# Graph layer, edge stage: the message stays in PSUM, its rounding follows the silu, its low part is made in mid slot

## The chip, the cores and the metric

One core of one Trainium2 chip. The metric is the device time of one execution, in microseconds, lower is better; before the change it is 2055.34 us (median of 3, 2055.14 to 2057.98).

## The reference

A graph layer over 3,125 nodes and 103,125 edges sorted by target, width 256, and then a feed-forward layer on selected nodes. The stage that matters computes one message for each edge and sums the messages by node:

```python
hi, hj = h[ei], h[ej]
x = jnp.concatenate((hi, hj, d2), axis=-1)
msg = jax.nn.silu(x @ mW1 + mb1)
msg = _layer_norm(msg, ln_g, ln_b)
msg = jax.nn.silu(msg @ mW2 + mb2)
agg = jax.ops.segment_sum(msg, ei, num_segments=h.shape[0])
```

All in float32; `ei` is `dst`, `ej` is `src`.

## The kernel before

A first stage sorts the edges into tiles of 128 that touch one block of 125 nodes, and makes tables of the node terms. The edge stage handles two tiles (a pair) in one slot of a software pipeline: 429 pairs, loops of six slots, each engine with its own fixed order of work. In slot t, GpSimd gathers the source rows of pair t; TensorE does the first matmul for pair t-2, the sum by node for t-17, the transposes for t-11 and the second matmul for t-13; ScalarE does the silu of the second matmul for t-15, the normalisation for t-10, the rounding of the message (`high`) for t-15, the copy of the transposes for t-12 and the first silu for t-4; VectorE adds the sums of t-18 to `agg`, makes the one-hots for t-1 and t-15, the hidden sum for t-2, the statistics for t-4 and the remainder of the message (`low`) for t-15. The message is split in two because the sum by node runs on the rounded fp32r type, in two parts. Buffers are few (`ps2` has two, `high` and `low` three), and semaphores couple the engines slot by slot. Every third slot has five small operations for the variance on VectorE, a root on GpSimd (L989) and a shift on VectorE (L1189), for which the normalisation waits. A node stage follows.

Of the kernel before, what the change touches and what calls it, by code (L numbers as in the profile page):

```python
# [10 lines left out]
ALU = mybir.AluOpType  # L11
# [46 lines left out]
def build(nc, io):  # L58
# [17 lines left out]
    with ExitStack() as whole:  # L76
# [802 lines left out]
        with ExitStack() as ctx:  # L879
# [11 lines left out]
            act1 = sb("act1", [P, RING, 2, D], F32)  # L891
            normed = sb("normed", [P, 2, 2, D], F32)
            nT = sb("nT", [P, 2, 2, 2, P], F32)
            msg = rec_rest[:, 0:6 * D].rearrange("p (k n d) -> p k n d", k=3, n=2)
            high = sb("high", [P, 3, 2, D], F32R)
            low = sb("low", [P, 3, 2, D], F32R)
            spare = rec_rest[:, 6 * D + P + 12:6 * D + P + 12 + 132]
# [47 lines left out]
            def has(t, lag):  # L945

                return not isinstance(t, int) or 0 <= t - lag < PAIRS
# [69 lines left out]
            @block.scalar  # L1017
            def _(act):

                def slot(t, d, j):  # L1020
                    if has(t, 15):
                        act.wait_ge(s_second, t - 14)
                        need(act, s_sum, t - 17)
                        nc.scalar.activation(msg[:, (j - 15) % 3, :, :], ps2[:, (j - 15) % 2, :, :], ACT.Silu).then_inc(s_msg, 1)  # L1024
                    if has(t, 10):
                        g = (j - 10) // 3
                        act.wait_ge(s_rstd, 2 * d + g + 1)
                        need(act, s_nx, t - 11)
                        for n in range(2):
                            k = 2 * ((j - 10) % 3) + n  # L1030
                            ins = nc.scalar.activation(normed[:, (j - 10) % 2, n, 0:D - 1], act1[:, (j - 10) % RING, n, 0:D - 1],  # L1031
                                                       ACT.Identity, scale=rstd_e[:, g % 2, k:k + 1],
                                                       bias=shift[:, g % 2, k:k + 1])
                        ins.then_inc(s_norm, 1)
                    if has(t, 15):
                        act.wait_ge(s_msg, t - 14)
                        nc.scalar.activation(high[:, (j - 15) % 3, :, :], msg[:, (j - 15) % 3, :, :], ACT.Copy).then_inc(s_high, 1)  # L1037
                    if has(t, 12):
                        act.wait_ge(s_nx, t - 11)
                        need(act, s_second, t - 13)  # L1040
                        nc.scalar.activation(nT[:, (j - 12) % 2, :, :, :], psM[:, (j - 12) % 2, :, :, :], ACT.Copy).then_inc(s_nT, 1)  # L1041
                    if has(t, 4):
                        act.wait_ge(s_hid, t - 3)
                        need(act, s_norm, t - 9)
                        nc.scalar.activation(act1[:, (j - 4) % RING, :, :], g_rows[:, (j - 4) % RING, :, :],  # L1045
                                             ACT.Silu).then_inc(s_act1, 1)

                def body(d):
                    for j in range(RING):
                        slot(d * RING + j, d, j)  # L1050

                def bc(v):
                    return v.rearrange("(a n) -> a n", a=1)

                todo = [(wts[0][:, :, :], uW1.rearrange("(k p) n -> p k n", p=P)),
                        (wts[1][:, :, :], uW2.rearrange("(k p) n -> p k n", p=P)),
                        (wts[2][:, :], ub1.rearrange("(k p) -> p k", p=P)),
                        (wts[3][:, :], bc(ub2).broadcast_to([P, D])),
                        (wts[4][:, :], wr.rearrange("n a -> a n").broadcast_to([P, D])),
                        (wts[5][:, :], bc(br).broadcast_to([P, 1]))]  # L1060

                filling(body)
                for to, frm in todo:
                    act.dma_start(to, frm, allow_slow_non_contiguous=True).then_inc(s_late, 16)
                act.dma_start(x_sb[:, :, :], x_v).then_inc(s_xin, 16)
                with act.Fori(PEEL, DG) as d:
                    body(d)
                draining(body)
                act.wait_ge(s_late, 16 * len(todo))
                act.wait_ge(s_xin, 16)  # L1070

            @block.tensor
            def _(pe):
                regs = [pe.alloc_register(f"pe_block{n}") for n in range(RING)]

                def prepare(d):

                    lo = d * RING - 2
                    n0, n1 = 0, RING
                    if isinstance(lo, int):  # L1080
                        n0, n1 = max(-lo, 0), min(n1, PAIRS - lo)
                    if n1 > n0:
                        pe.reg_load(regs[n0:n1], pair_block[0:1, bass.ds(lo + n0, n1 - n0)])

                def slot(t, d, j):
                    if has(t, 2):
                        k = (j - 2) % RING
                        if k % 3 == 0:
                            pe.wait_ge(s_ew_in[k // 3], 16 * (d + 1 if j >= 2 else d))
                        pe.wait_ge(s_ohT, t - 1)  # L1090
                        need(pe, s_hid, t - 3)
                        b = pe.snap(regs[j], min_val=0, max_val=BLOCKS - 1)
                        for n in range(2):
                            for part in range(2):
                                rows = a_sb[:, bass.ds(b, 1), part, :].rearrange("p a n -> p (a n)")
                                mm = pe.matmul(psH[:, j % 2, n, :], ohT[:, k, n, :], rows,  # L1096
                                               start=(part == 0), stop=(part == 1))
                        mm.then_inc(s_first, 1)
                    if has(t, 17):
                        k = (j - 17) % 3  # L1100
                        pe.wait_ge(s_low, t - 16)
                        pe.wait_ge(s_ohf, t - 16)
                        need(pe, s_agg, t - 18)
                        to = psG[0:NB, (j - 17) % 2, 0:D]
                        for n in range(2):
                            pe.matmul(to, ohf[:, k, n, :], high[:, k, n, :], start=(n == 0), stop=False)  # L1106
                            mm = pe.matmul(to, ohf[:, k, n, :], low[:, k, n, :], start=False, stop=(n == 1))  # L1107
                        mm.then_inc(s_sum, 1)
                    if has(t, 11):
                        if isinstance(t, int) and t == 11:  # L1110
                            pe.wait_ge(s_one, 1)
                        pe.wait_ge(s_norm, t - 10)
                        need(pe, s_nT, t - 12)
                        for n in range(2):
                            for q in range(2):
                                mm = pe.transpose(psM[:, (j - 11) % 2, n, q, :], normed[:, (j - 11) % 2, n, q * P:(q + 1) * P],  # L1116
                                                  identf[:, :])
                        mm.then_inc(s_nx, 1)
                    if has(t, 13):
                        pe.wait_ge(s_nT, t - 12)  # L1120
                        need(pe, s_msg, t - 14)
                        for n in range(2):
                            for q in range(2):
                                mm = pe.matmul(ps2[:, (j - 13) % 2, n, :], nT[:, (j - 13) % 2, n, q, :], w2g[:, q, :],  # L1124
                                               start=(q == 0), stop=(q == 1))
                        mm.then_inc(s_second, 1)

                def body(d):
                    prepare(d)
                    for j in range(RING):  # L1130
                        slot(d * RING + j, d, j)

                filling(body)
                with pe.Fori(PEEL, DG) as d:
                    body(d)
                draining(body)

            @block.vector
            def _(dve):
# [52 lines left out]
                def slot(t, d, j):  # L1192
# [13 lines left out]
                    if has(t, 15):  # L1206
                        need(dve, s_sum, t - 17)
                        V.tensor_tensor(ohf[:, (j - 15) % 3, :, :], nodes.unsqueeze(1).broadcast_to([P, 2, NB]),  # L1208
                                        loc_e[:, bass.ds(2 * t - 30, 2)].unsqueeze(2).broadcast_to([P, 2, NB]),
                                        ALU.is_equal).then_inc(s_ohf, 1)  # L1210
                    variance(t, d, j, 5)
                    shifts(t, d, j)
                    if has(t, 2):
# [5 lines left out]
                    if has(t, 4):  # L1219
# [3 lines left out]
                            ins = V.bn_stats(stat[:, q // 3, 2 * (q % 3) + n, :, :].rearrange("p h w -> p (h w)"),  # L1223
                                             act1[:, q, n, :])
                        ins.then_inc(s_bn, 1)
                    if has(t, 15):
                        dve.wait_ge(s_high, t - 14)
                        k = (j - 15) % 3
                        V.tensor_tensor(low[:, k, :, :], msg[:, k, :, :], high[:, k, :, :], ALU.subtract).then_inc(s_low, 1)  # L1229

                def body(d):
                    prepare(d)
# [359 lines left out]
```

## Time and profile before

| What | Value |
|---|---|
| Time, median of 3 | 2055.34 us |
| Profiled execution: its time, its span | 2057.45 us, 2055.7 us |
| Busy over the span: TensorE, VectorE, ScalarE, GpSimd | 88%, 88%, 77%, 67% |
| TensorE clock granted over the span | 0.955 of full speed |
| silu to `msg` (L1024), from PSUM | 588 ns each |
| rounding to `high` (L1037), from SBUF | 622 ns each |
| copy to `nT` (L1041), from PSUM | 582 ns each |
| first silu (L1045) | 623 ns each |
| `low` (L1229), from two SBUF tiles | 680 ns each |
| hidden sum (L1217), one source in PSUM | 683 ns each |
| addition to `agg` (L1156), one-hots (L1203, L1208) | 413, 371, 408 ns each |
| statistics (L1223) | 411 ns each, two a slot |

The durations are the means of single instructions. Instructions of one engine overlap a little, so a row of starts tells the engine's real pace better than a sum of durations. The ends of matmuls are modelled.

### The profile page before, as it was taken

How to read it: one execution, taken by the hardware profiler on the slowest of the kernel's cores; microseconds unless marked ns; L12 is line 12 of the kernel's file. 1: busy time of each engine (PE TensorE's matmuls, PEld its weight loads, DVE VectorE, ACT ScalarE, POOL GpSimd, SP SyncE). 2: the span in 40 equal slices, each digit the busy share in tenths (PEclk: the TensorE clock that was granted, in tenths of full speed). 3: DMA queues.
4: the chain of work that ended last, by engine and by line, in shares of the span. 5: the costliest groups of instructions: out<-in, count | busy, mean ns of one | idle time of the engine just before them, and what ended most of it. 6: DMA issues, size and time to landing. Idle time of an engine off the chain costs nothing. (4 is left out here: it accounts for less than half of the span.)

```text
span 2055.7 us, 47339 instructions
## 1 busy us (share of the span) xinstructions
PE 1813.1 (88%) x11549; PEld 1589.1 (77%) x11550; DVE 1803.1 (88%) x4660; ACT 1584.7 (77%) x3326; POOL 1373.6 (67%) x1293
## 2 busy tenths in 40 slices
PE   3546762599999999999999999999999999999996
PEld 2335551489998999999989889899899899777774
DVE  5999996589999999999999999999999999564995
ACT  2547873389999999999999999999999999423321
POOL 5566876678888888888888888888888886003000
PEclk8988985699999999999999999999999999999998
DMA  4000111454333333333333333333333336101001
GB/s 137 1 3 24 37 33 59 121 173 110 105 100 107 104 100 107 102 105 103 101 107 102 102 107 102 102 107 100 105 105 101 105 104 69 44 1 31 1 1 63
DMA packets 109681, 169.22 MB, mean 82 GB/s; under 512 B 42641, under 2 KB 79427, under 8 KB 109373
## 3 DMA queue, kind: packets, MB, share of 16 engines
q0 software_dynamic: 43168, 114.55, 22.1%
q1 hardware_dynamic: 61504, 48.91, 7.7%
q10 hardware_dynamic: 4954, 5.08, 0.8%
q8 instruction: 29, 0.48, 0.1%
q14 instruction: 26, 0.21, 0.0%
HBM read 156.30 MB, written 11.74 MB: 82 GB/s over the span
## 5 line engine op out<-in xcount | busy, mean ns | idle before, releaser
L1000 POOL DMA_INDIRECT g_rows<-b_table,idx_ring x816 | 848.5, 1040 | 237.1 <-issue 212.5
L1124 PE MATMUL ps<-w2g,nT 128*128 128x256 f32 x3432 | 811.9, 379 | 1.2 <-ACT rec L1024 1.2
L1124 PEld LDWEIGHTS ps<-w2g,nT 128*128 128x128 f32 x3432 | 618.6, 190 | 67.8 <-ACT rec L1024 1.4
L1031 ACT ACTIVATE normed<-act,rec 128x255 f32<-128x255 f32 x858 | 467.7, 596 | 82.9 <-DVE rec L1189 78.7
L1096 PE MATMUL psH<-a_sb,ohT 128*128 x1716 | 345.1, 324 | 39.3 <-DVE ohT L1203 36.5
L1096 PEld LDWEIGHTS psH<-a_sb,ohT 128*128 128x128 f32 x1716 | 257.9, 192 | 94.1 <-issue 71.0
L1223 DVE BATCH_NORM_STATS2 rec<-act 128x6 f32<-128x256 f32 x858 | 317.5, 411 | 1.9 <-ACT act L1045 1.9
L1217 DVE TENSOR_TENSOR g_rows<-psH,g_rows 128x512 f32<-128x512 f32 x429 | 292.9, 683 | 10.2 <-DMA g_rows<-b_table,rec 6.3
L1229 DVE TENSOR_TENSOR low<-rec,high 128x512 fp32r<-128x512 f32 x429 | 291.8, 680 | 7.3 <-ACT high L1037 7.3
L1045 ACT ACTIVATE act<-g_rows 128x512 f32<-128x512 f32 x429 | 267.5, 623 | 14.2 <-DVE g_rows L1217 14.0
L1037 ACT ACTIVATE high<-rec 128x512 fp32r<-128x512 f32 x429 | 266.9, 622 | 0.2
L1116 PE MATMUL psM<-identf,normed 128*128 128x128 f32 x1716 | 258.1, 273 | 0.0
L1024 ACT ACTIVATE rec<-ps 128x512 f32<-128x512 f32 x429 | 252.1, 588 | 4.1 <-PE psG L1107 4.1
L1041 ACT ACTIVATE nT<-psM 128x512 f32<-128x512 f32 x429 | 249.8, 582 | 1.2 <-PE ps L1124 1.2
L989 POOL TENSOR_TENSOR rec<-rec,exph 128x6 f32<-128x6 f32 x143 | 225.9, 1579 | 15.2 <-DVE rec L1181 12.2
L1106 PE MATMUL psG<-high,ohf 128*125 128x256 f32 x858 | 223.8, 283 | 1.5 <-DVE agg L1156 1.5
L1107 PE MATMUL psG<-low,ohf 128*125 128x256 f32 x858 | 223.3, 282 | 0.0
L1116 PEld LDWEIGHTS psM<-identf,normed 128*128 128x128 f32 x1716 | 200.9, 141 | 0.0
L1156 DVE TENSOR_TENSOR agg<-psG,agg 125x256 f32 x429 | 177.4, 413 | 2.0 <-PE psG L1107 1.6
L1208 DVE TENSOR_TENSOR ohf<-rec 128x250 fp32r<-128x250 f32 x429 | 174.9, 408 | 0.0
L1203 DVE TENSOR_SCALAR ohT<-loc_rows,node_col 125x256 fp32r<-125x256 bf16 x429 | 159.2, 371 | 3.8 <-DMA loc_rows<-loc_d 3.8
L1106 PEld LDWEIGHTS psG<-high,ohf 128*125 128x125 f32 x858 | 159.2, 185 | 2.2 <-DVE low L1229 1.5
(202 smaller groups left out, 2331.3 us busy)
## 6 DMA issues: line engine op xcount, KB each, us to landing
loc_rows<-loc_d SPq DMA_DIRECT2D x143, 187.5 KB
g_rows<-b_table,idx_ring POOLq DMA_INDIRECT x816
h_sb<-in_x SPq DMA_DIRECT2D x1, 3125.0 KB
b_table<-b_out SPq DMA_DIRECT2D x25, 125.0 KB
x_all<-in_x ACTq DMA_DIRECT2D x1, 3125.0 KB
out<-x_all SPq DMA_DIRECT2D x5, 625.0 KB
ohT<-ew_d SPq DMA_DIRECT2D x143, 9.0 KB
idx_ring<-rec SPq DMA_DIRECT2D x136, 3.0 KB
```

Source lines behind the costliest of these rows:

```text
L1000: pool.indirect_dma_start(g_rows[:, j, n, :], None, b_table[:, :], bass.IndirectOffsetOnAxis(ap=which, axis=0)).then_inc(s_gather[j], 16)
L1024: nc.scalar.activation(msg[:, (j - 15) % 3, :, :], ps2[:, (j - 15) % 2, :, :], ACT.Silu).then_inc(s_msg, 1)
L1031: ins = nc.scalar.activation(normed[:, (j - 10) % 2, n, 0:D - 1], act1[:, (j - 10) % RING, n, 0:D - 1], ACT.Identity, scale=rstd_e[:, g % ...
L1037: nc.scalar.activation(high[:, (j - 15) % 3, :, :], msg[:, (j - 15) % 3, :, :], ACT.Copy).then_inc(s_high, 1)
L1045: nc.scalar.activation(act1[:, (j - 4) % RING, :, :], g_rows[:, (j - 4) % RING, :, :], ACT.Silu).then_inc(s_act1, 1)
L1096: mm = pe.matmul(psH[:, j % 2, n, :], ohT[:, k, n, :], rows, start=(part == 0), stop=(part == 1))
L1106: pe.matmul(to, ohf[:, k, n, :], high[:, k, n, :], start=(n == 0), stop=False)
L1116: mm = pe.transpose(psM[:, (j - 11) % 2, n, q, :], normed[:, (j - 11) % 2, n, q * P:(q + 1) * P], identf[:, :])
L1124: mm = pe.matmul(ps2[:, (j - 13) % 2, n, :], nT[:, (j - 13) % 2, n, q, :], w2g[:, q, :], start=(q == 0), stop=(q == 1))
L1217: V.tensor_tensor(g_rows[:, k, :, :], psH[:, j % 2, :, :], g_rows[:, k, :, :], ALU.add).then_inc(s_hid, 1)
L1223: ins = V.bn_stats(stat[:, q // 3, 2 * (q % 3) + n, :, :].rearrange("p h w -> p (h w)"), act1[:, q, n, :])
L1229: V.tensor_tensor(low[:, k, :, :], msg[:, k, :, :], high[:, k, :, :], ALU.subtract).then_inc(s_low, 1)
```

## The change

The silu writes its result back into its PSUM buffer. The rounding reads it there, directly behind the silu, and before the normalisation. VectorE computes `low` from PSUM and `high`, after the second one-hot and before the hidden sum, where it was last in the slot. The second matmul, which reuses the PSUM buffer of two pairs earlier, now waits for `low` of that pair and not for its silu. The buffer `msg` is gone. No pair moves to another slot.

```diff
-            msg = rec_rest[:, 0:6 * D].rearrange("p (k n d) -> p k n d", k=3, n=2)
...
                     if has(t, 15):
                         act.wait_ge(s_second, t - 14)
+                        nc.scalar.activation(ps2[:, (j - 15) % 2, :, :], ps2[:, (j - 15) % 2, :, :], ACT.Silu).then_inc(s_msg, 1)
+                        act.wait_ge(s_msg, t - 14)
                         need(act, s_sum, t - 17)
-                        nc.scalar.activation(msg[:, (j - 15) % 3, :, :], ps2[:, (j - 15) % 2, :, :], ACT.Silu).then_inc(s_msg, 1)
+                        nc.scalar.activation(high[:, (j - 15) % 3, :, :], ps2[:, (j - 15) % 2, :, :], ACT.Copy).then_inc(s_high, 1)
                     if has(t, 10):
...
-                    if has(t, 15):
-                        act.wait_ge(s_msg, t - 14)
-                        nc.scalar.activation(high[:, (j - 15) % 3, :, :], msg[:, (j - 15) % 3, :, :], ACT.Copy).then_inc(s_high, 1)
...
                     if has(t, 13):
                         pe.wait_ge(s_nT, t - 12)
-                        need(pe, s_msg, t - 14)
+                        need(pe, s_low, t - 14)
...
+                    if has(t, 15):
+                        dve.wait_ge(s_high, t - 14)
+                        k = (j - 15) % 3
+                        V.tensor_tensor(low[:, k, :, :], ps2[:, (j - 15) % 2, :, :], high[:, k, :, :], ALU.subtract).then_inc(s_low, 1)
                     variance(t, d, j, 5)
                     shifts(t, d, j)
...
-                    if has(t, 15):
-                        dve.wait_ge(s_high, t - 14)
-                        k = (j - 15) % 3
-                        V.tensor_tensor(low[:, k, :, :], msg[:, k, :, :], high[:, k, :, :], ALU.subtract).then_inc(s_low, 1)
```

## Rows read from the trace of the kernel before

**Rows 1.** Windows: the edge stage from 600 to 1,600 us; busy us by engine.

```profile
core 0: us, PE busy (x) PEld busy (x) DVE busy (x) ACT busy (x) POOL busy (x), PEclk, DMA share, GB/s
...
600.00:1600.00 1000.00, 990.27 (x6272) 903.04 (x6271) 945.23 (x2821) 947.93 (x1883) 819.12 (x732) 1.00 0.39 104
```

**Rows 2.** Waits from 600 to 1,600 us: total us, times, longest us.

```profile
DVE rec L1189 <- POOL rec L989: 53.5, 104, 0.7
ACT normed L1031 <- DVE rec L1189: 49.5, 93, 0.8
...
PE psH L1096 <- DVE ohT L1203: 9.2, 49, 0.2
```

**Rows 3.** Timeline near 1,204 us: start, duration, engine, line.

```profile
1203.05 1.89 PE L1124 MATMUL ps<-w2g,nT 128*128 128x256 f32 x8
...
1204.12 0.59 ACT L1024 ACTIVATE rec<-ps 128x512 f32<-128x512 f32 x1
...
1204.59 1.09 ACT L1031 ACTIVATE normed<-act,rec 128x255 f32<-128x255 f32 x2
```

## The prediction

> Where the change acts, the edge stage, TensorE sets the pace: it is busy 990 of 1,000 us [rows 1]. These 1,000 us hold about 313.8 slots (2,510 matmuls of the 256-wide kind, 8 to a slot), so a slot lasts 3.19 us. VectorE and ScalarE are busy 945 and 948 us, and most of their idle time is one wait, for GpSimd's root and then for the shift [rows 1, 2]. TensorE's own waits come to 9.2 us in this window [rows 2], so even a perfect change gains at most about 1% of the stage, some 13 us.
>
> The change removes no operation. It adds a dependence on ScalarE: the rounding now follows its own silu. Before, the next operation began 0.47 us after the silu's start though the silu takes 0.59 us [rows 3], so about 0.12 us of overlap is lost, and I estimate 0.05 us more for the handover. Reading PSUM instead of SBUF gives back some 0.04 us (582 against 622 ns in the table). Net 0.13 us a slot, 41 us in the window, against 52 us of ScalarE idle time [rows 1, 2]: ScalarE becomes nearly as full as TensorE.
>
> It also ties the engines closer. The PSUM buffer is now free only after VectorE's low part, and not after the silu. A ring appears: statistics, sum, two one-hots, low part, second matmul, copy of nT, first silu, and statistics again, across two slots. By the table's durations and 1.89 us for the matmuls [rows 3] it takes about 5.8 us, plus handovers and, in one slot of three, five small operations; two slots are 6.37 us. So it just fits, and I expect jitter, the root's 0.7 us waits above all [rows 2], to reach TensorE now: about 0.05 us a slot over 429 slots, 20 us.
>
> Strongest way to the other side: with the low part earlier, VectorE delivers the one-hot in time, TensorE's waits for it vanish, and the kernel ends at 2045 us.
>
> I predict 2076 us, range 2046 to 2122; chances: faster 0.16, same 0.20, slower 0.64.

## The result, and the profile after

The changed kernel takes 2042.64 us (median of 8, 2038.16 to 2044.56) against 2054.19 us before (median of 8 on the same chips): ratio 0.9938, 95% interval 0.9927 to 0.9949. It is 11.6 us faster. The profiled execution after took 2038.11 us, with a span of 2036.4 us. That is 19.3 us under the profiled execution before (2057.45 us), so the two traces show more gain than the medians.

Windows of the changed kernel, the edge stage from 600 to 1,600 us; the columns are those of [rows 1]:

```profile
600.00:1600.00 1000.00, 998.93 (x6346) 920.72 (x6345) 957.62 (x2857) 972.68 (x1905) 773.77 (x741) 1.00 0.39 105
```

In the same 1,000 us TensorE did 6,346 matmuls where it had done 6,272, and GpSimd was busy 774 us instead of 819. Of the 256-wide matmuls of line 1124, now 1122, there were 2,541 for 2,510; at eight to a slot that is 317.6 slots for 313.8, or 18.89 us for six slots (one turn of the loop) instead of 19.12. Over 429 slots that is some 17 us. The granted clock was full (1.00) in both windows, so it plays no part.

The waits in the same stretch of the changed kernel (who waited, for what, total us, times, longest us):

```profile
POOL g_rows L999 <- issue: 181.9, 578, 2.0
POOL g_rows L999 <- ACT act L1043: 41.9, 57, 1.9
DVE agg L1154 <- issue: 30.8, 53, 0.6
...
ACT high L1025 <- ACT ps L1022: 9.5, 53, 0.2
DVE rec L1187 <- POOL rec L988: 1.9, 4, 0.7
...
PEld ps L1122 <- DVE low L1212: 1.2, 2, 0.6
```

Against [rows 2]: VectorE's wait for the root fell from 53.5 to 1.9 us, and ScalarE's wait for the shift and TensorE's for the one-hot are no longer in the list. In their place GpSimd itself now waits, up to 2.0 us at a time. Before, its longest wait was 0.3 us, which is the gap that stands before nearly every gather in every run. This is seen in GpSimd's own groups: mean duration, and its idle time. Before (groups by line, 600 to 1,600 us, GpSimd only):

```profile
L1000 POOL DMA_INDIRECT g_rows<-b_table,idx_ring x627 | 651.5, 1039 | 179.0 <-issue 163.1 <-ACT act L1045 15.8
L989 POOL TENSOR_TENSOR rec<-rec,exph 128x6 f32<-128x6 f32 x105 | 168.0, 1600 | 2.2
```

After, the same view:

```profile
L999 POOL DMA_INDIRECT g_rows<-b_table,idx_ring x635 | 629.3, 991 | 223.8 <-issue 181.9 <-ACT act L1043 41.9
L988 POOL TENSOR_TENSOR rec<-rec,exph 128x6 f32<-128x6 f32 x106 | 145.4, 1372 | 2.5
```

Before, 651.5 + 168.0 us of work and 181.2 us of gaps make 1,000.7 us, the whole window: GpSimd had no time to spare, and no gap of it is longer than 0.3 us: it waited for no other engine, while others waited for it. Six slots hold 12 gathers and two roots: 12 x 1.039 + 2 x 1.600 = 15.67 us, and 3.47 us of gaps make 19.14 us, which is the period. After, 12 x 0.991 + 2 x 1.372 and the same gaps make 18.1 us, 0.8 us under the new period.

Where the root's time went is seen in the timeline of the kernel before, at two roots (start, duration, engine, line). One that begins together with the first one-hot:

```profile
1206.44 0.41 DVE L1156 TENSOR_TENSOR agg<-psG,agg 125x256 f32 x1
1206.78 0.37 DVE L1203 TENSOR_SCALAR ohT<-loc_rows,node_col 125x256 fp32r<-125x256 bf16 x1
1206.78 1.35 POOL L989 TENSOR_TENSOR rec<-rec,exph 128x6 f32<-128x6 f32 x1
```

and one that begins with the low part:

```profile
1215.65 1.90 POOL L989 TENSOR_TENSOR rec<-rec,exph 128x6 f32<-128x6 f32 x1
1215.66 0.67 DVE L1229 TENSOR_TENSOR low<-rec,high 128x512 fp32r<-128x512 f32 x1
```

Of the 105 roots of the window, 53 took between 1.3 and 1.4 us, and 52 took 1.7 us or more, and it was in exactly these 52 that the low part ran in the root's first 0.95 us. In the changed kernel 102 of 106 took 1.3 to 1.4 us.

The changed kernel has a new pacer. The silu (L1022) and the rounding (L1025) on ScalarE, from the changed kernel's timeline:

```profile
1211.01 0.59 ACT L1022 ACTIVATE ps<-ps 128x512 f32<-128x512 f32 x1
1211.70 0.60 ACT L1025 ACTIVATE high<-ps 128x512 fp32r<-128x512 f32 x1
...
1214.18 0.59 ACT L1022 ACTIVATE ps<-ps 128x512 f32<-128x512 f32 x1
1214.94 0.60 ACT L1025 ACTIVATE high<-ps 128x512 fp32r<-128x512 f32 x1 [0.18 <-ACT ps L1022]
...
1217.42 0.59 ACT L1022 ACTIVATE ps<-ps 128x512 f32<-128x512 f32 x1
1218.12 0.60 ACT L1025 ACTIVATE high<-ps 128x512 fp32r<-128x512 f32 x1
...
1220.59 0.59 ACT L1022 ACTIVATE ps<-ps 128x512 f32<-128x512 f32 x1
1221.21 0.60 ACT L1025 ACTIVATE high<-ps 128x512 fp32r<-128x512 f32 x1
...
1223.69 0.59 ACT L1022 ACTIVATE ps<-ps 128x512 f32<-128x512 f32 x1
```

From silu to silu these slots last 3.17, 3.24, 3.17 and 3.10 us; the other two of the six last 3.10 us each. Together that is 18.88 us, the new period. In the 1,000 us ScalarE waited for another engine only 4 times, 1.2 us in all, so by its own row of starts it set the pace after the change. Before, its slot took 2.98 us (1204.12 to 1207.10 us in its timeline) where it did not wait for the root.

### The profile page after: what moved, and what is told of

It is laid out like the page before. It is cut to its first block and busy times, and to the rows that moved or that the text cites. A ratio compares the mean times of both kernels' runs of the same rounds, so it can differ in the third digit from the quotient of the medians.

```text
span 2036.4 us, 47339 instructions
## 1 busy us (share of the span) xinstructions
PE 1809.0 (89%) x11549; PEld 1597.6 (78%) x11550; DVE 1806.3 (89%) x4660; ACT 1604.0 (79%) x3326; POOL 1303.9 (64%) x1293
## 5 line engine op out<-in xcount | busy, mean ns | idle before, releaser
L999 POOL DMA_INDIRECT g_rows<-b_table,idx_ring x816 | 809.0, 991 | 292.3 <-issue 230.9
L1122 PE MATMUL ps<-w2g,nT 128*128 128x256 f32 x3432 | 820.3, 382 | 7.5 <-DVE low L1212 7.3
L1032 ACT ACTIVATE normed<-act,rec 128x255 f32<-128x255 f32 x858 | 463.3, 589 | 12.3 <-DVE rec L1187 11.6
L1094 PE MATMUL psH<-a_sb,ohT 128*128 x1716 | 353.8, 329 | 23.3 <-DVE ohT L1201 21.8
L1094 PEld LDWEIGHTS psH<-a_sb,ohT 128*128 128x128 f32 x1716 | 265.8, 193 | 59.0 <-issue 39.1
L1212 DVE TENSOR_TENSOR low<-ps,high 128x512 fp32r<-128x512 f32 x429 | 292.0, 681 | 5.3 <-ACT high L1025 5.3
L1025 ACT ACTIVATE high<-ps 128x512 fp32r<-128x512 f32 x429 | 256.2, 597 | 34.5 <-ACT ps L1022 12.4
L1022 ACT ACTIVATE ps<-ps 128x512 f32<-128x512 f32 x429 | 253.1, 590 | 4.2 <-PE ps L1122 4.2
L988 POOL TENSOR_TENSOR rec<-rec,exph 128x6 f32<-128x6 f32 x143 | 197.2, 1379 | 17.0 <-DVE rec L1179 13.8
```

The source lines that it names most:

```text
L999: pool.indirect_dma_start(g_rows[:, j, n, :], None, b_table[:, :], bass.IndirectOffsetOnAxis(ap=which, axis=0)).then_inc(s_gather[j], 16)
L1022: nc.scalar.activation(ps2[:, (j - 15) % 2, :, :], ps2[:, (j - 15) % 2, :, :], ACT.Silu).then_inc(s_msg, 1)
L1025: nc.scalar.activation(high[:, (j - 15) % 3, :, :], ps2[:, (j - 15) % 2, :, :], ACT.Copy).then_inc(s_high, 1)
L1094: mm = pe.matmul(psH[:, j % 2, n, :], ohT[:, k, n, :], rows, start=(part == 0), stop=(part == 1))
L1212: V.tensor_tensor(low[:, k, :, :], ps2[:, (j - 15) % 2, :, :], high[:, k, :, :], ALU.subtract).then_inc(s_low, 1)
```

## Experiments

Each run is compared with the kernel before as measured beside it (2055.73 us for the first four runs, 2054.39 us for the last two), and where two runs are set against each other it is by their distances from it.

Theory 1: GpSimd set the pace, held up by VectorE's low part with its two SBUF sources, and the gain comes from its PSUM source. Theory 2, the rival: the gain comes from the new order on ScalarE and VectorE.

### The new order, with the message in SBUF

Against the changed kernel (the wait for the old sum also stands ahead of the silu again):

```diff
-nc.scalar.activation(ps2[:, (j - 15) % 2, :, :], ps2[:, (j - 15) % 2, :, :], ACT.Silu)
+nc.scalar.activation(msg[:, (j - 15) % 3, :, :], ps2[:, (j - 15) % 2, :, :], ACT.Silu)
...
-nc.scalar.activation(high[:, (j - 15) % 3, :, :], ps2[:, (j - 15) % 2, :, :], ACT.Copy)
+nc.scalar.activation(high[:, (j - 15) % 3, :, :], msg[:, (j - 15) % 3, :, :], ACT.Copy)
...
-                        need(pe, s_low, t - 14)
+                        need(pe, s_msg, t - 14)
...
-V.tensor_tensor(low[:, k, :, :], ps2[:, (j - 15) % 2, :, :], high[:, k, :, :], ALU.subtract)
+V.tensor_tensor(low[:, k, :, :], msg[:, k, :, :], high[:, k, :, :], ALU.subtract)
```

> The new order on ScalarE and VectorE is kept, but the message lies in SBUF again, so VectorE's low part reads two SBUF tiles and the second matmul waits only for the silu. Theory 1 (GpSimd paced the stage before, and a VectorE operation with two SBUF sources holds GpSimd up; the gain comes from the PSUM source): root near 1600 ns and gather near 1039 ns in the mean, time 2050 to 2056 us. Theory 2 (the gain comes from the order: low made earlier in the slot and high right behind the silu, so that a late root and the shift no longer reach TensorE): time 2040 to 2045 us, whatever the root and the gather take.

Measured: 2151.11 us, ratio 1.0465 (1.0445 to 1.0484). Groups and then waits of this kernel, 600 to 1,600 us:

```profile
L1000 POOL DMA_INDIRECT g_rows<-b_table,idx_ring x584 | 647.8, 1109 | 167.0 <-issue 147.5 <-ACT act L1044 19.5
...
L989 POOL TENSOR_TENSOR rec<-rec,exph 128x6 f32<-128x6 f32 x98 | 185.1, 1888 | 2.2
```

```profile
DVE rec L1188 <- POOL rec L989: 121.3, 97, 1.3
...
PE psH L1095 <- DVE ohT L1202: 66.1, 97, 0.9
```

The order alone does not bring the gain; it costs 95 us. Every root now takes 1.8 us or more, GpSimd's queue is full again (647.8 + 185.1 + 169.2 us), and the wait for the root is passed on to TensorE. Theory 2 falls. Theory 1 had the direction and the cause, but its 2050 to 2056 us were far too low: it had taken the durations as fixed, while the new order makes all the roots collide, not half of them.

### The old order, with only the low part's operand in PSUM

Against the kernel before:

```diff
                         pe.wait_ge(s_ohT, t - 1)
+                        need(pe, s_low, t - 16)
...
-V.tensor_tensor(low[:, k, :, :], msg[:, k, :, :], high[:, k, :, :], ALU.subtract)
+V.tensor_tensor(low[:, k, :, :], psH[:, j % 2, :, :], high[:, k, :, :], ALU.subtract)
```

> The kernel before with one operand changed: the low part, at its old place, takes its first operand from the PSUM buffer psH instead of the message in SBUF (its values are then meaningless; TensorE waits in front of psH also for the low part of two slots earlier). Theory 1: root near 1370 ns, gather near 990 ns, VectorE's wait for the root shrinks from 53 us to under 15 us in the stretch 600 to 1600 us, time 2038 to 2045 us. Theory 2: time 2051 to 2056 us, since no order has changed.

The operand is another PSUM buffer, not the message, so the remainder of the message is left out and the sums by node are not the true ones; the operations and their sizes stay.

Measured: 2025.65 us, ratio 0.9844 (0.9826 to 0.9863): 30.1 us faster than before, where the whole change brought 11.6 us. Windows, and then GpSimd's groups, of the same stretch:

```profile
600.00:1600.00 1000.00, 1000.00 (x6446) 933.77 (x6445) 979.89 (x2899) 993.94 (x1934) 796.44 (x752) 1.00 0.39 106
```

```profile
L1000 POOL DMA_INDIRECT g_rows<-b_table,idx_ring x644 | 649.9, 1009 | 201.3 <-issue 179.3 <-ACT act L1045 21.8
L989 POOL TENSOR_TENSOR rec<-rec,exph 128x6 f32<-128x6 f32 x108 | 146.9, 1360 | 2.5
```

Theory 1 holds in its cause: 107 of the 108 roots take 1.3 to 1.4 us, and GpSimd has time to spare. Its 2038 to 2045 us were too high. What neither theory had is that TensorE can go faster than the 18.9 us for six slots of the changed kernel: here 2,576 wide matmuls are 322 slots, or 18.63 us for six. ScalarE is busy 994 us here, but it is not the pacer: it starts the copy of the transposes some 0.63 us after the rounding, where it had done so after 0.52 us in the kernel before, so TensorE holds it back.

### The kernel before with a lighter root

```diff
-pool.tensor_tensor(rstd_e[:, par, :], var_e[:, par, :], exph[:, 0:6], ALU.pow)
+pool.tensor_tensor(rstd_e[:, par, :], var_e[:, par, :], exph[:, 0:6], ALU.mult)
```

> The kernel before with the root on GpSimd replaced by a multiplication of the same shape (the normalisation then has wrong factors). If that shortens the operation by 0.3 us or more, theory 1, in which GpSimd's queue sets the period of 19.14 us for six slots (12 gathers of 1.039, two roots of 1.600, 3.47 us of gaps), expects TensorE's period of 18.9 us, so 2038 to 2045 us. Theory 2 has the root's lateness, not GpSimd's load, as the cause, and would expect some gain too, if the root ends earlier; so this run tells only whether GpSimd sets the pace at all: with no GpSimd limit it stays at 2052 to 2056 us.

Measured: 2017.04 us, ratio 0.9810 (0.9793 to 0.9826). GpSimd's groups in the same stretch:

```profile
L1000 POOL DMA_INDIRECT g_rows<-b_table,idx_ring x645 | 726.6, 1127 | 248.7 <-issue 195.0 <-ACT act L1045 53.7
...
L989 POOL TENSOR_TENSOR rec<-rec,exph 128x6 f32<-128x6 f32 x107 | 23.7, 221 | 2.2
```

The normalisation's true factors are left out. With the root at 221 ns instead of 1,600, and nothing else changed, 39 us go. The run alone does not tell the root's lateness from GpSimd's load; together with GpSimd's full window before, and no wait of its own over 0.3 us, it shows that GpSimd set the pace. The low part still has two SBUF sources and now falls on the gathers, which take 1.127 us, but the sum of 12 x 1.127 + 2 x 0.221 us and 3.47 us of gaps, 17.4 us, fits the period. The stretch has the same 322 slots as the run before this one; so 18.63 us is TensorE's own pace, and two quite different ways of relieving GpSimd end at it. The further 8.6 us of this run (12.2 between the two profiled executions) arise as the pipeline fills: from 300 to 500 us TensorE did 897 matmuls here and 817 in the run before this one; at 20 to a slot the 80 are 12 us.

### The changed kernel with more work on GpSimd

```diff
+pool.tensor_tensor(rec_rest[:, 0:6], exph[:, 0:6], exph[:, 0:6], ALU.mult)
 pool.tensor_tensor(rstd_e[:, par, :], var_e[:, par, :], exph[:, 0:6], ALU.pow)
```

> The changed kernel with one more small operation on GpSimd (a multiplication of 128x6 values that nothing reads) in front of each root. GpSimd now has 0.8 us to spare in six slots (12 gathers of 0.991, two roots of 1.372, gaps of 3.47 us, together 18.1 of 18.9 us). With x us for the operation, theory 1 expects a period of the larger of 18.9 and 18.1 + 2x us, at 71.5 periods: for x = 0.7, 19.5 us and 2085 us; for x = 0.3 no change. Theory 2 expects a change of under 5 us, as the root's wait has more slack now.

Measured: 2052.14 us, ratio 0.9975 (0.9966 to 0.9985): 3.6 us under its before, where the changed kernel was 11.6 us under its own, so 8 us are lost. The operation took 231 ns, so GpSimd's sum is 18.1 + 0.5 = 18.6 us, still under the period, and no change was expected. The period rose to 18.99 us for six slots (2,528 wide matmuls in the stretch). Both theories missed. The miss has a sign in the waits of this kernel:

```profile
PEld ps L1123 <- DVE low L1213: 6.1, 25, 0.7
DVE rec L1188 <- POOL rec L989: 4.8, 9, 0.8
```

TensorE's weight loads waited for the low part 25 times instead of twice. A likely reading, not tested, is that the changed kernel has so little room between VectorE and TensorE that a root that comes a little later shows in the end.

### Parts of the order, with the operand in PSUM

The first run takes the old order with the PSUM operand, and moves the rounding alone to its new place behind the silu:

```diff
                         nc.scalar.activation(msg[:, (j - 15) % 3, :, :], ps2[:, (j - 15) % 2, :, :], ACT.Silu).then_inc(s_msg, 1)
+                        act.wait_ge(s_msg, t - 14)
+                        nc.scalar.activation(high[:, (j - 15) % 3, :, :], msg[:, (j - 15) % 3, :, :], ACT.Copy).then_inc(s_high, 1)
```

> The kernel before with the low part's first operand from psH (as in psum_source_only, 2025.65 us) and, beside it, the rounding right behind its silu on ScalarE; the low part stays last in VectorE's slot and the second matmul waits only for the silu. Theory A (the 17 us by which the changed kernel stands above psum_source_only come from the tie: the second matmul waits for the low part, in a ring over two slots): 2023 to 2030 us. Theory B (they come from ScalarE's slot, which is 3.11 us from start to start where TensorE's is 3.105): 2036 to 2043 us, with high waiting for the silu 0.08 us each time and six slots in 18.9 us.

Measured: 2029.94 us, ratio 0.9883 (0.9866 to 0.9899), 24.5 us under its before; 2,560 wide matmuls in the stretch, 18.75 us for six slots. Theory A's range holds, at its edge, and theory B's does not, but B's mechanism is there. ScalarE's timeline in this run:

```profile
1277.38 0.58 ACT L1024 ACTIVATE rec<-ps 128x512 f32<-128x512 f32 x1
1277.99 0.63 ACT L1026 ACTIVATE high<-rec 128x512 fp32r<-128x512 f32 x1
1278.53 1.08 ACT L1033 ACTIVATE normed<-act,rec 128x255 f32<-128x255 f32 x2
1279.51 0.58 ACT L1040 ACTIVATE nT<-psM 128x512 f32<-128x512 f32 x1
1279.99 0.62 ACT L1044 ACTIVATE act<-g_rows 128x512 f32<-128x512 f32 x1
1280.51 0.58 ACT L1024 ACTIVATE rec<-ps 128x512 f32<-128x512 f32 x1
```

The slot takes 3.13 us from silu to silu, with no wait for another engine, and six are 18.8 us: ScalarE sets the pace here, a little above TensorE's 18.63 us. The rounding's new place thus costs 0.12 us of a period, 8.6 us over the 429 slots. The time shows only 4 to 6 us of it. Between the two profiled executions the filling of the pipeline makes up the rest: from 300 to 500 us TensorE did 864 matmuls here and 817 with the rounding at its old place.

The second run keeps both new orders, puts the message back in SBUF and loosens the tie of the second matmul to the low part. Against the changed kernel, without the lines of the message:

```diff
-                        need(pe, s_low, t - 14)
+                        need(pe, s_msg, t - 14)
...
                         pe.wait_ge(s_ohT, t - 1)
+                        need(pe, s_low, t - 15)
...
-V.tensor_tensor(low[:, k, :, :], ps2[:, (j - 15) % 2, :, :], high[:, k, :, :], ALU.subtract)
+V.tensor_tensor(low[:, k, :, :], psH[:, (j - 1) % 2, :, :], high[:, k, :, :], ALU.subtract)
```

> The changed kernel's orders on ScalarE and VectorE, but the message lies in SBUF, and the low part takes its first operand from the older psH buffer (its values are then meaningless), so that the second matmul waits only for the silu and the first matmul of the next slot for the low part: the ring is 1.5 us looser. Theory A (the tie): 2023 to 2030 us, TensorE 1,000 us busy from 600 to 1600 us. Theory B (ScalarE's order): 2036 to 2043 us, as in the run with the high part early alone. Theory C (the low part in mid slot leaves only the statistics to cover VectorE's turn of the loop, 0.6 us): 2036 to 2043 us here and about 2026 us in the run with the high part early alone.

Measured: 2058.45 us (median of 10, 2046.83 to 2061.70), ratio 1.0013 (0.9995 to 1.0031): slower than any of the three theories had it. One root of this kernel in the timeline:

```profile
1206.01 0.34 DVE L1203 TENSOR_SCALAR ohT<-loc_rows,node_col 125x256 fp32r<-125x256 bf16 x1
1206.02 1.86 POOL L989 TENSOR_TENSOR rec<-rec,exph 128x6 f32<-128x6 f32 x1
1206.26 0.41 DVE L1208 TENSOR_TENSOR ohf<-rec 128x250 fp32r<-128x250 f32 x1
```

The roots are long again, 1,794 ns in the mean, though the low part has one source in PSUM; most begin with the first one-hot, and the second one-hot, with two sources in SBUF, follows. GpSimd's queue is full again (818.9 us busy, no gap over 0.3 us), and the period is 19.15 us. The run thus did not isolate the tie. Why these roots are long, where those that began with the same one-hot in the kernel before took 1.36 us, is open.

## Why the prediction was wrong

**The main cause, which the prediction left out.** GpSimd set the pace of the edge stage, not TensorE, and the change relieved it. Giving VectorE's low part a first operand in PSUM instead of SBUF, with every order kept, brought the kernel from 2055.7 to 2025.7 us; the root on GpSimd went from 1.60 to 1.36 us in the mean and the gather from 1.039 to 1.009 us. (That operand was another buffer, so this kernel leaves out the true remainder; its operations are the same.) Replacing the root by a light operation in the kernel before, with nothing else changed, brought 2017.0 us. With the new order but the message in SBUF the kernel took 2151.1 us, 95 us over its before, where with the message in PSUM it was 11.6 us under; its roots took 1.89 us. The prediction had called the PSUM source a matter of 0.04 us a slot on ScalarE and had put its effect on GpSimd at nothing, without a reason. In its own sum, 2055 us and 20 us of jitter, the term of minus 30 us is missing; with it the sum gives 2045 us, near the measured 2042.6 us. That agreement is partly luck, as the 20 us had another reason (below).

On what the collision is: before, all 52 roots that overlapped the two-SBUF low part in their first 0.95 us took 1.7 us or more, the other 53 took 1.3 to 1.4 us, and with one operand in PSUM 107 of 108 took the short time. The Trainium skill, page "SBUF — State Buffer", section "Who interferes with whom", says that a VectorE instruction with two SBUF inputs contends with a GpSimd instruction that reads SBUF. It also says that one with at most one SBUF input, outside the modes that use two ports, does not. The traces agree for the low part, by the numbers above.

**"TensorE sets the pace: it is busy 990 of 1,000 us."** This is the step that failed. The ends of matmuls are modelled and they overlap, so 990 us busy did not mean 1% of room. With GpSimd out of the way TensorE did 6,446 matmuls in the 1,000 us where it had done 6,272, 2.8% more, and its weight loads were busy 934 us instead of 903. The prediction's list of waits of the kernel before also had a row that it did not use, the idle time of TensorE's weight loads once a turn of the loop:

```profile
PEld psH L1096 <- issue: 30.7, 53, 0.6
```

With the operand in PSUM no such row is left. The Trainium skill says in "Trainium Kernel Development and Optimization", section "Performance Expectations", that matmul busy time is a bad metric for how close a kernel is to its roofline, and the busy share of the weight loads a good one. The trace agrees: the 903 us of the weight loads left room for the 934 us, the 990 us seemed to leave none. The bound drawn from the 990 us, "at most 13 us", was about what came out (11.6 us), by chance: the real room was 30 us or more.

**VectorE's and ScalarE's waits for the root.** The prediction read them, 53.5 and 49.5 us, as spare time of these two engines. They were the sign of the pacer. GpSimd's own lines said so: 819 us busy, and a gap of 0.3 us before nearly every gather, never longer; busy time and gaps filled the window. After the change the gaps before gathers reach 2.0 us.

**ScalarE's loss, estimated at 0.13 us a slot and at no cost in time.** The mechanism was right, the size and the price were not. Where ScalarE did not wait, its slot took 2.98 us before and takes 3.15 us in the mean after, 0.17 us more. The rounding begins 0.62 us after its silu in three slots of six and 0.70 to 0.77 us in the other three, 0.67 in the mean, where the operation behind the silu had begun after 0.48 us; reading from PSUM gives back 0.03 us a slot. In the 1,000 us a register operation of ScalarE's sequencer stands between the silu's end and the rounding in all 159 late slots and in none of the 158 others. The program has a wait for an old sum by node there, which the change put between the two. That sum had ended 0.6 us or more before, so the wait itself was over. That the register operation makes the delay is a reading that no run tested. In the three kernels with the rounding behind the silu that keep this wait ahead of the silu, and read the message from SBUF, the rounding begins after 0.61 us in every slot. ScalarE's spare time against TensorE's 3.105 us a slot was only 0.125 us. So ScalarE did not become "nearly as full as TensorE": its starts alone add up to 18.88 us for six slots, which is the period of the changed kernel, and it waited for other engines 1.2 us in 1,000. With the rounding moved alone, still reading SBUF, its slot took 3.13 us, the period was 18.75 us, and the time 2029.9 us (24.5 us under its before, instead of 30.1).

**The ring, estimated at 20 us lost in all.** From the 30.1 us of the PSUM operand to the 11.6 us of the whole change 18.5 us are given back, so the size was near. The reason was mostly another. TensorE's own pace is 18.63 us for six slots and the changed kernel's period is 18.89; over 429 slots the difference is 18.6 us, and ScalarE's slot accounts for it; as the filling of the pipeline differs by several us from run to run, so close a match with the 18.5 us is luck. TensorE's listed waits for the low part are 1.9 us in 1,000. Its largest listed idle time, 10.1 us in all before the weights of the first matmul (26 times), is there also, at 10.8 us, in the kernel with only the rounding moved, which has no tie to the low part. The tie is seen now and then, as near 1,208 us of the changed kernel (timeline):

```profile
1207.10 0.68 DVE L1212 TENSOR_TENSOR low<-ps,high 128x512 fp32r<-128x512 f32 x1
...
1207.90 1.59 PEld L1122 LDWEIGHTS ps<-w2g,nT 128*128 128x128 f32 x8 [0.24 <-issue]
```

The transposes were loaded by 1207.66, the low part ended at 1207.78, and the second matmul's weights followed at 1207.90. The trace puts these 0.24 us down to "issue", and only the program says that it is the wait for the low part. No run took the tie or ScalarE's loss alone out of the changed kernel: the one that loosened the tie had long roots again (1.79 us, 2058.5 us). So that ScalarE set the pace after the change is read from the trace, and the tie's own share stays open. With 0.23 us more work on GpSimd for each root the changed kernel lost 8 us, though GpSimd's sum still fitted the period, so there is little room beside ScalarE.

**The path to the other side**, earlier one-hots and 2045 us, gave nearly the measured time but not the reason. The one-hots did come in time, because the root was no longer late, and not because of the low part's place: with the low part last and its operand in PSUM, TensorE's wait for them, 9.2 us before, is gone too.

## What to carry to other kernels

Before naming the engine that sets the pace, add up busy time and fixed gaps of every engine over one turn of the loop, GpSimd's too; the one whose sum is the period is the pacer, and the engines that wait for it only look spare. Do it again with what the change adds: here ScalarE's slot went from 2.98 to 3.15 us while TensorE's stood at 3.105, and the pace went over to ScalarE. When an operand moves between SBUF and PSUM, ask not only what it does to its own engine: here VectorE's low part took 680 ns either way, and the gain was on GpSimd. Try the move of the operand apart from a new order: alone it gave 30 us, and the order that came with it gave 18.5 of them back.

## What the runs showed of the hardware

How long GpSimd is held up depends on which VectorE operations follow one another. A root lasts 1.36 us undisturbed and 1.84 us in the mean where the two-SBUF low part (0.68 us) runs in its first 0.95 us. Gathers, undisturbed 0.95 us, are held up too: in the kernel before, the 90 that began while the low part ran alone took 1.22 us in the mean; with its operand in PSUM 83 such gathers took 0.95 us. In the run with the new order and the message in SBUF, the 49 gathers that began while the one-hot of line 1202 ran took 1.89 us in the mean. Its timeline shows one:

```profile
1204.63 0.34 DVE L1202 TENSOR_SCALAR ohT<-loc_rows,node_col 125x256 fp32r<-125x256 bf16 x1
1204.83 1.89 POOL L1000 DMA_INDIRECT g_rows<-b_table,idx_ring  x1 [0.30 <-issue]
1204.89 0.41 DVE L1207 TENSOR_TENSOR ohf<-rec 128x250 fp32r<-128x250 f32 x1
...
1205.22 0.68 DVE L1213 TENSOR_TENSOR low<-rec,high 128x512 fp32r<-128x512 f32 x1
```

The second one-hot and the low part, each with two SBUF sources, follow without a break from 1204.89 to 1205.90, 1.01 us, and the gather is 0.94 us late. In the kernel before, where the hidden sum with one source in PSUM follows the one-hots, the 53 gathers that began in the first one-hot took 1.29 us, 0.34 us late beside a second one-hot of 0.41 us.

Roots are less plain. In the kernel before, 28 roots began within 0.01 us of a first one-hot, and all took 1.35 to 1.36 us; with the tie loosened 57 did, and 56 of them took 1.87 to 1.91 us. So the order of the starts does not tell, at this resolution, which engine is held up. A small change of order can move all the roots, not some, into or out of the collision: 1.60 us in the mean before, 1.37 after, 1.89 with the message back in SBUF, 1.79 with the tie loosened.

A root by power took GpSimd 1.36 us for 128x6 values and a multiplication of the same shape 0.22 us.

VectorE's turn of the loop can cost idle time. With the low part last (1.4 us of work with the statistics) no gap over 0.12 us stands at the turn; in the changed kernel, with only the statistics (0.74 us) last, VectorE stood idle 0.6 us at each turn, 30.8 us in the 1,000. It is not the order alone: the two runs that had the statistics last and long waits for the root (121.3 and 55.8 us) show no idle time at the turn.
